# Gate tiles ordered by channel half and activated in halves, with a new timetable, in a Mamba-and-experts layer on one core

## The chip, the cores and the metric

The kernel runs on one core of a Trainium2 chip. The metric is the device time of one execution in microseconds (us), the median of three runs. Five engines work at once and meet only through semaphores: TensorE (PE, with its weight loads, PEld, beside it), VectorE (DVE), ScalarE (ACT), GpSimd (POOL) and SyncE (SP), which here only issues DMAs.

## The reference, cut to what matters

The input is 4 batches of 256 steps with 512 features. All arithmetic is in float32.

```
xn   = layernorm(x)
u, gate = split(xn @ W_in.T)                    # 1024 channels each
u    = silu(conv4(u) + conv_b)                  # causal, 4 taps, per channel
dt, B, C = split(u @ Wx.T, [32, 48])            # 32, 16, 16; each rms-normalised
delta = softplus(dt @ Wdt.T + dt_bias)
state = exp(delta * A) * state + delta * u * B  # 16 states a channel, over 256 steps
y    = sum(state * C) + u * D_param
s    = (y * silu(gate)) @ W_out.T
g    = silu(expert(xn))                         # 1 of 8 experts a token, the arg max of gate logits
out  = x + s * g
```

## The kernel before, in words

A *unit* is 128 channels of one batch; there are 32, eight to a batch (`JT`). A *chunk* is 4 of the 16 states of a unit over its 256 steps, a tile of 128 x 1024; there are 128, four to a unit, numbered `q`. A *pair* is two units.

For a chunk, ACT writes exp(delta x A) into one of two PSUM tiles (`dA`, line 641, four instructions). DVE multiplies w = delta x u by B (the *product*, `st<-wp,bb`, line 849) two chunks ahead, and runs the recurrence as a scan (line 860). POOL multiplies the states by C (line 538). PE sums the states of a unit into the PSUM tile `yp` by transposing matmuls (line 1067, `sum_states`), two chunks behind. Six state tiles go round (`R_STATE`), so a product waits for the sum of the chunk six before it. For the units in `POOLED_UNITS`, the second chunk's product is made by POOL (line 529), three chunks ahead, in place of DVE.

Around this stands everything else, cut into tasks of two letters: `U` `UA` `UC` `SU` (projection, its eviction, convolution, silu of a pair), `X`...`XN` (B, C and dt of a batch and their norm), `D` `DX` `DE` `DP` `DW` `DM` (delta of a pair and w = delta x u; `DM` copies w to PSUM for DVE), `G` `GA` `SG` (gate projection by tile of 128 steps x 512 channels, its copy into `gt` by ACT at line 753, its silu by ACT at line 777), `Y` (y times gate, line 1034, DVE), `B` `BA` (transposing it), `LG` `CH` `RT` `RO` `RP` `SC` (logits, choice, ranking and places of the tokens by expert, scatter), `XT` `XA` `E` `EV` (an expert tile: transpose, copy, matmuls, eviction on DVE at line 1039), `FG` `SF` (gathering expert rows and their silu), `O` `OM` `OA` `OP` and the like (output projection and residual).

The order is written by hand. `AT` gives each task the chunk `q` in which it stands; `FIRST` ranks the tasks within one `q`. Every engine walks through the same plan and issues its own parts, each engine strictly in order: in `q`, ACT first writes the exponentials of chunk q+1, DVE scans chunk q and makes the product of chunk q+2, POOL multiplies chunk q by C, PE sums chunk q-2 (ahead of the tasks, except when that is the first chunk of a unit, and then behind them), and then come the tasks. A `silu` needs another function table on ACT than `exp`; each run of adjacent silu tasks has a table load ahead and one behind (line 682). The first 27 lines of the plan, up to chunk 1, are spelled out in `timetable`. Two PSUM tiles (`mp`) serve all other matmul groups in turn; a group waits until the group before it in its tile has been evicted.

Gate tiles are numbered g = 0 to 3. In the kernel before, tiles 0 and 1 hold the two channel halves of the first 128 steps, and 2 and 3 those of the other 128. `SG` of a batch waits for all four and treats 128 x 2048 in one instruction, and each `Y` of the batch waits for it. The first batch's tiles 0, 1 and 2 are split into single matmul steps between other work (`SPLIT_GATES`); 0 and 1 go to the spare PSUM tile `yp`, and 2 shares the stretch with the logits `LG`.

Of the kernel before, what the change touches and what calls it, by code (L numbers as in the profile page):

```python
# [30 lines left out]
TT = TOKENS // P  # L31
# [8 lines left out]
GJ = 4  # L40
# [51 lines left out]
POOLED_UNITS = (3, 4, 5, 6, 7, 8, 10, 11, 12, 13, 14, 16, 17, 18, 19, 20, 21, 22, 23, 24, 26, 29, 30, 31)  # L92
B_LOAD_AT = ((28, 27, 28, 30), (25, 26, 26, 27), (28, 25, 27, 29))
AT = {
# [43 lines left out]
}  # L138

FIRST = ("UA", "OQ", "FG", "OA", "OP", "XP", "XR", "XM", "XN", "E", "RO", "O", "DP", "BE", "OM", "UC", "D", "SU",  # L140
         "EV", "OF", "X", "CH", "G", "DE", "GA", "OL", "BL", "DW", "BA", "XT", "SC", "B", "U", "DM", "RT", "OR",
         "Y", "DX", "XA", "XS", "RP")
# [3 lines left out]
SPLIT_GATES = ((0, 0), (0, 1), (0, 2))  # L146


def tasks_of(kind):
# [14 lines left out]
    if kind in ("O", "OM"):  # L164
        return [(kind,) + t for t in halves]
    if kind == "OA":
        return [(kind, b, tt) for b, tt, h in halves if h]
# [6 lines left out]
    count = {"Y": UNITS, "B": PAIRS - 1, "BA": PAIRS - 1, "SG": BATCHES, "SF": BATCHES - 1, "SC": TT}.get(kind, 2)  # L174
# [3 lines left out]
def timetable():  # L178
    at = {q: [] for q in range(-1, LAST + 1)}

    def put(q, *task):
# [13 lines left out]
    at[1] = [("TA", 7), ("GA", 0, 1), ("LG", 4), ("LG", 5), ("G", 0, 2), ("LG", 6), ("GP", 0, 2, 1), ("LG", 7), ("GP", 0, 2, 2),  # L195
             ("GP", 0, 2, 3)]
    at[2] = [("GA", 0, 2)]
# [4 lines left out]
    for q in range(3, LAST + 1):  # L202
        at[q].sort(key=lambda t: FIRST.index("SU" if t[0] in ("SG", "SF") else t[0]))
# [62 lines left out]
def ssm_moe_program(nc, x, w_u, w_g, chan, w_x, w_dt, norm_w, gate_b, gate_w, exp_w, exp_b, w_out, consts, out):  # L266
# [6 lines left out]
    with ctx:  # L273
# [343 lines left out]
        def _(act):  # L617
# [73 lines left out]
            for q, tasks in PLAN:  # L691
# [11 lines left out]
                for at, t in enumerate(tasks):  # L703
# [44 lines left out]
                    if t[0] == "GA":  # L748
                        _, b, g = t
                        if b >= 2:  # L750
                            act.wait_ge(y_taken, JT * (b - 1))
                        tt, col = divmod(g * GW, CHAN)
                        nc.scalar.activation(gt[:, b % 2, tt, col:col + GW], m[:, 0:GW],
                                             ACT.Copy).then_inc(freed["G"], 1)
# [18 lines left out]
                    if t[0] == "SG":  # L773
                        b = t[1]
                        act.wait_ge(freed["G"], GJ * (b + 1))
                        g = gt[:, b % 2, :, :].rearrange("p t c -> p (t c)")
                        nc.scalar.activation(g, g, ACT.Silu).then_inc(silu_g, 1)  # L777
# [42 lines left out]
        def _(dve):  # L820
# [145 lines left out]
            for q, tasks in PLAN:  # L966
# [13 lines left out]
                for t in tasks:  # L980
# [45 lines left out]
                    if t[0] == "Y":  # L1026
# [4 lines left out]
                        dve.wait_ge(silu_g, b + 1)  # L1031
# [30 lines left out]
        def _(pe):  # L1062
# [27 lines left out]
            def gate_piece(m, b, g, k):  # L1090

                tt, col = divmod(g * GW, CHAN)
                at = (TB * b + tt) * P
                return mm(m[:, 0:GW], xnt[:, k, at:at + P], wg[:, k, col:col + GW], k == 0, k == KT - 1)
# [217 lines left out]
```

## Time and profile before

| | us |
|---|---|
| median of 3 runs | 528.17 (527.38 to 529.56) |
| the profiled execution | 531.28 |
| its span, first to last instruction | 529.5 |
| DVE busy | 490.3 |
| POOL busy | 423.0 |
| ACT busy | 375.3 |
| PE busy | 443.4, at a mean granted clock of 0.929 |

The span is what the profiler saw between the first and the last instruction; 1.8 us of the profiled execution lie around it. Busy times are sums over an engine's instructions. Up to about 47 us the kernel starts up, from there to 519 us it runs chunk after chunk, and the last 10 us are the tail.

### The profile page before, as it was taken

How to read it: one execution, taken by the hardware profiler on the slowest of the kernel's cores; microseconds unless marked ns; L12 is line 12 of the kernel's file. 1: busy time of each engine (PE TensorE's matmuls, PEld its weight loads, DVE VectorE, ACT ScalarE, POOL GpSimd, SP SyncE). 2: the span in 40 equal slices, each digit the busy share in tenths (PEclk: the TensorE clock that was granted, in tenths of full speed). 3: DMA queues.
4: the chain of work that ended last, by engine and by line, in shares of the span. 5: the costliest groups of instructions: out<-in, count | busy, mean ns of one | idle time of the engine just before them, and what ended most of it. 6: DMA issues, size and time to landing. Idle time of an engine off the chain costs nothing. (4 is left out here: it accounts for less than half of the span.)

```text
span 529.5 us, 7039 instructions
## 1 busy us (share of the span) xinstructions
PE 443.4 (84%) x2192; PEld 323.5 (61%) x2192; DVE 490.3 (93%) x472; ACT 375.3 (71%) x809; POOL 423.0 (80%) x221
## 2 busy tenths in 40 slices
PE   6999986899879989989886698989769655765996
PEld 4857665556546757566656575767558544664764
DVE  3779789989989999999999989999999999999994
ACT  1565786577998756587999758676997756986550
POOL 1027539999949668899879989999889999899993
PEclk9998997999999999999997897999997877878999
DMA  8629402757237790436027500002005402200002
GB/s 268 268 76 392 190 10 110 230 218 268 91 132 267 288 355 25 163 136 246 15 57 278 202 4 0 21 0 81 20 22 171 147 22 59 59 2 0 22 21 78
DMA packets 21476, 66.38 MB, mean 125 GB/s; under 512 B 2784, under 2 KB 3040, under 8 KB 19264
## 3 DMA queue, kind: packets, MB, share of 16 engines
q1 hardware_dynamic: 18336, 57.02, 30.6%
q0 software_dynamic: 2256, 8.13, 4.3%
q10 hardware_dynamic: 848, 0.79, 0.5%
q8 instruction: 17, 0.28, 0.2%
q14 instruction: 19, 0.16, 0.1%
HBM read 53.74 MB, written 12.19 MB: 125 GB/s over the span
## 5 line engine op out<-in xcount | busy, mean ns | idle before, releaser
L538 POOL TENSOR_TENSOR st<-st,cb 128x1024 f32<-128x1024 f32 x127 | 297.8, 2363 | 40.5 <-DVE st L860 29.0
L860 DVE TENSOR_TENSOR_SCAN st<-dA,st 128x1024 f32<-128x1024 f32 x128 | 290.2, 2278 | 4.2 <-ACT dA L641 3.5
L641 ACT ACTIVATE dA<-dl,ch 128x255 f32<-128x255 f32 x512 | 212.5, 465 | 53.7 <-DVE st L860 53.6
L1067 PE MATMUL yp<-cst,st 128*128 128x128 f32 x1024 | 139.8, 293 | 19.1 <-POOL st L538 18.8
L1067 PEld LDWEIGHTS yp<-cst,st 128*128 128x128 f32 x1024 | 127.7, 153 | 30.0 <-POOL st L538 24.2
L849 DVE TENSOR_TENSOR st<-wp,bb 128x1024 f32<-128x1024 f32 x103 | 123.5, 1200 | 2.5 <-PE yp L1067 0.9
L1064 PE MATMUL mp<-shared,yd 128*128 128x256 f32 (+1 forms) x224 | 62.4, 433 | 4.2 <-DVE fg L1047 2.6
L1064 PE MATMUL mp<-wg,xnt 128*128 128x512 f32 x112 | 58.3, 666 | 3.4 <-ACT yd L764 2.5
L529 POOL TENSOR_TENSOR st<-wsb,bb 128x1024 f32<-128x1024 f32 x24 | 56.7, 2363 | 0.0
L1064 PE MATMUL mp<-shared,xgt 128*128 128x512 f32 x120 | 54.3, 596 | 0.9 <-DVE yr L1039 0.5
L1064 PEld LDWEIGHTS mp<-shared,yd 128*128 128x128 f32 x224 | 44.4, 205 | 15.8 <-issue 4.8
L1064 PE MATMUL mp<-xnt,wu 128*128 128x256 f32 x224 | 50.7, 381 | 0.4 <-DVE yr L1039 0.3
L1064 PEld LDWEIGHTS mp<-xnt,wu 128*128 128x128 f32 x224 | 41.9, 190 | 8.2 <-issue 1.3
L1064 PEld LDWEIGHTS mp<-wg,xnt 128*128 128x128 f32 x112 | 22.6, 214 | 27.6 <-issue 23.0
L894 DVE SCALAR_TENSOR_TENSOR ur<-mp,ch,ur 128x255 f32<-128x255 f32 (+2 forms) x84 | 33.8, 474 | 3.0 <-ACT ur L730 3.0
L1064 PEld LDWEIGHTS mp<-shared,xgt 128*128 128x128 f32 x120 | 21.6, 190 | 23.3 <-issue 22.4
L1067 PE MATMUL yp<-cst,ud 128*128 128x128 f32 x64 | 14.2, 306 | 20.3 <-DVE ygt L1034 20.3
L551 POOL TENSOR_TENSOR rstd<-mv,half 128x1 f32<-128x1 f32 x8 | 5.3, 668 | 30.6 <-DVE mv L877 30.6
L682 ACT ACT_TABLE_LOAD x23 | 29.5, 1283 | 0.4
L730 ACT ACTIVATE ur<-mp,ch 128x256 f32<-128x256 f32 x28 | 14.2, 556 | 19.4 <-PE mp L1064 19.4
L1067 PEld LDWEIGHTS yp<-cst,ud 128*128 128x128 f32 x64 | 8.3, 154 | 30.8 <-issue 28.3
L567 POOL TENSOR_TENSOR dl<-dl,spx 128x512 f32<-128x512 f32 x15 | 19.1, 1275 | 7.2 <-ACT spx L816 7.2
(129 smaller groups left out, 402.7 us busy)
## 6 DMA issues: line engine op xcount, KB each, us to landing
shared<-in_exp_w SPq DMA_DIRECT2D x15, 1024.0 KB, 5.3
bb<-bc_by_state SPq DMA_DIRECT2D x16, 512.0 KB, 4.7
cb<-bc_by_state SPq DMA_DIRECT2D x16, 512.0 KB, 6.0
tokens_by_expert<-xr POOLq DMA_DIRECT2D x1, 3840.0 KB, 14.4
fg<-tokens_by_expert SPq DMA_DIRECT2D x15, 256.0 KB, 5.6
ebr<-in_exp_b SPq DMA_DIRECT2D x15, 256.0 KB, 6.4
expert_rows<-yr SPq DMA_DIRECT2D x15, 256.0 KB, 2.2
shared<-in_x SPq DMA_DIRECT2D x8, 256.0 KB, 8.5
```

The costliest lines, as they stand in the source:

```text
L529: nc.gpsimd.tensor_tensor(state(q), wsb[:, (i % 2) * STEPS:(i % 2 + 1) * STEPS].unsqueeze(1).broadcast_to([P, NC, STEPS]), bb[:, c * CW:(c ...
L538: nc.gpsimd.tensor_tensor(st[:, q % R_STATE, :], st[:, q % R_STATE, :], cb[:, c * CW:(c + 1) * CW], ALU.mult).then_inc(cm_done, 1)
L551: nc.gpsimd.tensor_tensor(rstd[:, t[1]:t[1] + 1], mv[:, t[1], 1:2], half[:, 0:1], ALU.pow).then_inc(rstd_done, 1)
L567: nc.gpsimd.tensor_tensor(d, d, spx[:, :], ALU.add).then_inc(delta_done, 1)
L641: last = nc.scalar.activation(dA[q % 2][:, n * STEPS + 1:(n + 1) * STEPS], dl[:, i % R_DELTA, 1:STEPS], ACT.Exp, scale=ch[:, j, at:at + 1])
L682: nc.scalar.preload_act_table_set(name)
L730: last = nc.scalar.activation(ur[:, (2 * p + h) % R_U, :], m[:, h * STEPS:(h + 1) * STEPS], ACT.Identity, scale=ch[:, j, TAPS - 1:TAPS], b ...
L849: nc.vector.tensor_tensor(state(q), w[:, (i % 2) * STEPS:(i % 2 + 1) * STEPS].unsqueeze(1).broadcast_to([P, NC, STEPS]), rows.rearrange("p ...
L860: nc.vector.tensor_tensor_scan(st[:, q % R_STATE, :], dA[q % 2][:, :], st[:, q % R_STATE, :], 0.0, ALU.mult, ALU.add).then_inc(scan_done, 1)
L894: ins = nc.vector.scalar_tensor_tensor(out=o[:, k:STEPS], in0=m[:, h * STEPS:(h + 1) * STEPS - k], scalar=ch[:, j, TAPS - 1 - k:TAPS - k], ...
L1064: return nc.tensor.matmul(o, l, r, start=start, stop=stop, skip_group_check=True)
L1067: return nc.tensor.matmul(o, src, ident, is_transpose=True, start=start, stop=stop, skip_group_check=True)
```

## The change

Five things change together.

1. Gate tiles are numbered by channel half: tiles 0 and 1 hold the first 512 channels of both step tiles, and 2 and 3 the other 512. `SG` becomes two tasks for each batch, each over 128 x 2 x 512, and the `Y` of the first four units of a batch waits for the first alone. The copy `GA` into the buffer of the batch two before waits for four of that batch's units at a time.
2. Of the first batch, tiles 0 and 1 stay where they were (`G 0,1` is now the lower half of the second 128 steps). Tile 2 leaves the stretch of the logits and goes to chunk 5, tile 3 goes from chunk 4 to chunk 6. The last four logits stand without gate steps between them.
3. `POOLED_UNITS` has 25 units where it had 24: unit 1 is added, 24 becomes 25, and 26 becomes 28.
4. Every list of `AT`, the order `FIRST` and the chunks at which B is reloaded (`B_LOAD_AT`) have new numbers.
5. Tasks in chunk 2 are sorted by `FIRST` too.

```
-POOLED_UNITS = (3, 4, 5, 6, 7, 8, 10, ..., 23, 24, 26, 29, 30, 31)
-B_LOAD_AT = ((28, 27, 28, 30), (25, 26, 26, 27), (28, 25, 27, 29))
+POOLED_UNITS = (1, 3, 4, 5, 6, 7, 8, 10, ..., 23, 25, 28, 29, 30, 31)
+B_LOAD_AT = ((28, 27, 29, 30), (26, 27, 30, 31), (29, 29, 29, 31))
-    "UA": (5, 7, 7, 22, 33, 37, 40, 53, 66, 81, 83, 83),
+    "UA": (5, 5, 7, 22, 33, 37, 40, 52, 68, 81, 83, 83),
-    "G": (4, 5, 9, 11, 19, 34, 36, 41, 51, 70, 72, 78, 81),
-    "SG": (6, 25, 57, 88),
+    "G": (5, 6, 10, 10, 10, 18, 34, 36, 41, 50, 70, 75, 77, 81),
+    "SG": (2, 7, 23, 25, 57, 57, 89, 95),
...
-SPLIT_GATES = ((0, 0), (0, 1), (0, 2))
+SPLIT_GATES = ((0, 0), (0, 1))
...
-    at[1] = [("TA", 7), ("GA", 0, 1), ("LG", 4), ("LG", 5), ("G", 0, 2), ("LG", 6), ("GP", 0, 2, 1), ("LG", 7), ("GP", 0, 2, 2),
-             ("GP", 0, 2, 3)]
-    at[2] = [("GA", 0, 2)]
+    at[1] = [("TA", 7), ("GA", 0, 1), ("LG", 4), ("LG", 5), ("LG", 6), ("LG", 7)]
...
-                            act.wait_ge(y_taken, JT * (b - 1))
-                        tt, col = divmod(g * GW, CHAN)
+                            act.wait_ge(y_taken, JT * (b - 2) + JT // 2 * (g // TB + 1))
+                        tt, col = g % TB, g // TB * GW
...
-                        b = t[1]
-                        act.wait_ge(freed["G"], GJ * (b + 1))
-                        g = gt[:, b % 2, :, :].rearrange("p t c -> p (t c)")
+                        _, b, h = t
+                        act.wait_ge(freed["G"], GJ * b + TB * (h + 1))
+                        g = gt[:, b % 2, :, h * GW:(h + 1) * GW]
                         nc.scalar.activation(g, g, ACT.Silu).then_inc(silu_g, 1)
...
-                        dve.wait_ge(silu_g, b + 1)
+                        dve.wait_ge(silu_g, 2 * b + 1 + j // (JT // 2))
```

On PE, from the last four logits (`gw`) to the second gate tile of the first batch after them, before and then now (`wg` is the gate projection, `wdt` the delta of a pair, `wu` the projection of a pair):

```order
L1064 MATMUL mp<-gw,xnt 128x8 x8
L1064 MATMUL mp<-wg,xnt 128x512
L1064 MATMUL mp<-gw,xnt 128x8 x4
L1064 MATMUL mp<-wg,xnt 128x512 x2
L1067 MATMUL yp<-cst,ud 128x128 x2
L1067 MATMUL yp<-cst,st 128x128 x16
L1064 MATMUL mp<-nt,wdt 128x256 x2
L1064 MATMUL mp<-xnt,wu 128x256 x8
L1067 MATMUL yp<-cst,st 128x128 x8
L1064 MATMUL mp<-wg,xnt 128x512 x4
```

```order
L1064 MATMUL mp<-gw,xnt 128x8 x16
L1064 MATMUL mp<-nt,wdt 128x256 x2
L1067 MATMUL yp<-cst,ud 128x128 x2
L1067 MATMUL yp<-cst,st 128x128 x16
L1064 MATMUL mp<-xnt,wu 128x256 x16
L1067 MATMUL yp<-cst,st 128x128 x8
L1064 MATMUL mp<-fg,cst 128x64 x2
L1067 MATMUL yp<-cst,st 128x128 x8
L1064 MATMUL mp<-wg,xnt 128x512 x8
```

The gate steps between the logits are gone, the delta and the projections of the next pairs have moved up, and two whole gate tiles (x8) stand behind the ranking of the tokens (`mp<-fg,cst`).

On ACT, from the first pair of exponentials after the copy of gate tile 1 (`gt<-yp`), before and then now:

```order
L753 ACTIVATE gt<-yp 128x512
L641 ACTIVATE dA<-dl,ch 128x255 x4
L753 ACTIVATE gt<-mp 128x512
L641 ACTIVATE dA<-dl,ch 128x255 x4
L651 ACTIVATE ud<-ur,ch 128x256
L799 ACTIVATE spx<-mp,ch 128x256 x2
```

```order
L753 ACTIVATE gt<-yp 128x512
L641 ACTIVATE dA<-dl,ch 128x255 x4
L682 ACT_TABLE_LOAD
L777 ACTIVATE gt<-gt 128x2x512
L682 ACT_TABLE_LOAD
L641 ACTIVATE dA<-dl,ch 128x255 x4
L651 ACTIVATE ud<-ur,ch 128x256
L641 ACTIVATE dA<-dl,ch 128x255 x4
```

Where ACT waited for gate tile 2 (`gt<-mp`), it now has two table loads and the silu of the first channel half; after that come the exponentials of chunk 4.

On PE in chunks 8 to 12, now (the second batch's first three gate tiles, `wg` x12, stand in one row ahead of the first `B`, `mp<-cst,ygt`, and of the sums of unit 2; before, they stood in chunks 5, 9 and 11 with sums between them):

```order
L1064 MATMUL mp<-nt,wdt 128x256 x2
L1067 MATMUL yp<-cst,st 128x128 x8
L1064 MATMUL mp<-wg,xnt 128x512 x12
L1067 MATMUL mp<-cst,ygt 128x128 x4
L1067 MATMUL yp<-cst,ud 128x128 x2
L1067 MATMUL yp<-cst,st 128x128 x24
L1067 MATMUL mp<-cst,fg 128x128 x4
```

The sums of chunk 8 (`yp<-cst,ud` and the first of `yp<-cst,st`) are behind all three tiles in PE's order.

## Rows read from the trace of the kernel before

**Rows 1.** Page, part 1: each engine's busy us (share of span) and instructions.

```profile
PE 443.4 (84%) x2192; PEld 323.5 (61%) x2192; DVE 490.3 (93%) x472; ACT 375.3 (71%) x809; POOL 423.0 (80%) x221
```

**Rows 2.** Page, part 5: count, then busy us, mean ns, idle before and its releaser.

```profile
L860 DVE TENSOR_TENSOR_SCAN st<-dA,st 128x1024 f32<-128x1024 f32 x128 | 290.2, 2278 | 4.2 <-ACT dA L641 3.5
L641 ACT ACTIVATE dA<-dl,ch 128x255 f32<-128x255 f32 x512 | 212.5, 465 | 53.7 <-DVE st L860 53.6
...
L849 DVE TENSOR_TENSOR st<-wp,bb 128x1024 f32<-128x1024 f32 x103 | 123.5, 1200 | 2.5 <-PE yp L1067 0.9
...
L529 POOL TENSOR_TENSOR st<-wsb,bb 128x1024 f32<-128x1024 f32 x24 | 56.7, 2363 | 0.0
...
L682 ACT ACT_TABLE_LOAD x23 | 29.5, 1283 | 0.4
```

**Rows 3.** Windows: stretch, us, busy (x) of PE, PEld, DVE, ACT, POOL; clock, DMA.

```profile
46.90:85.00 38.10, 35.22 (x159) 24.69 (x159) 33.56 (x56) 24.36 (x49) 20.71 (x12) 0.91 0.39 152
85.00:120.00 35.00, 28.95 (x129) 17.79 (x128) 31.94 (x22) 23.70 (x55) 34.22 (x18) 0.90 0.57 196
120.00:162.00 42.00, 37.68 (x182) 25.42 (x181) 39.21 (x37) 38.08 (x73) 33.03 (x16) 0.96 0.47 170
162.00:300.00 138.00, 120.53 (x596) 83.27 (x594) 133.97 (x115) 109.20 (x237) 115.54 (x56) 0.98 0.51 185
300.00:400.00 100.00, 85.62 (x440) 65.81 (x441) 98.41 (x91) 75.65 (x165) 92.61 (x46) 0.93 0.08 25
400.00:518.80 118.80, 87.98 (x466) 72.30 (x465) 116.74 (x81) 79.71 (x181) 113.75 (x57) 0.84 0.20 60
```

**Rows 4.** Timeline of DVE, 46 to 85 us: start, us, instruction, [idle before <- releaser].

```profile
57.81 2.29 DVE L860 TENSOR_TENSOR_SCAN st<-dA,st 128x1024 f32<-128x1024 f32 x1 [1.57 <-ACT dA L641]
...
61.80 2.29 DVE L860 TENSOR_TENSOR_SCAN st<-dA,st 128x1024 f32<-128x1024 f32 x1 [0.58 <-ACT dA L641]
...
65.59 2.43 DVE L894 SCALAR_TENSOR_TENSOR ur<-mp,ch,ur 128x255 f32<-128x255 f32 x6 [0.38 <-ACT ur L730]
...
74.75 0.42 DVE L1034 TENSOR_TENSOR ygt<-yp,gt 128x256 f32<-128x256 f32 x1 [1.25 <-ACT gt L777]
```

**Rows 5.** Timeline of ACT at three places.

```profile
55.63 0.60 ACT L753 ACTIVATE gt<-mp 128x512 f32<-128x512 f32 x1 [6.94 <-PE mp L1064]
...
377.19 1.04 ACT L783 ACTIVATE fg<-fg 128x1024 f32<-128x1024 f32 x1
...
389.20 1.92 ACT L777 ACTIVATE gt<-gt 128x2048 f32<-128x2048 f32 x1
```

**Rows 6.** Timeline of POOL at two places.

```profile
77.46 1.11 POOL L590 DMA_INDIRECT tokens_by_expert<-shared,slot  x1 [8.29 <-DVE ek L958]
...
478.13 2.36 POOL L538 TENSOR_TENSOR st<-st,cb 128x1024 f32<-128x1024 f32 x1 [0.95 <-DVE st L860]
```

**Rows 7.** Timeline of PE: steps of gate tiles, each matmul in two parts.

```profile
51.86 3.73 PE L1064 MATMUL mp<-wg,xnt 128*128 128x512 f32 x4
...
90.17 5.00 PE L1064 MATMUL mp<-wg,xnt 128*128 128x512 f32 x8
...
97.75 3.60 PE L1064 MATMUL mp<-wg,xnt 128*128 128x512 f32 x8
```

**Rows 8.** Windows of PE alone: stretch, us, busy, granted clock, DMA.

```profile
52.00:56.00 4.00, 4.00 (x11) 0.57 1.02 394
...
88.00:92.00 4.00, 3.60 (x11) 0.50 0.17 66
```

**Rows 9.** Timeline of DVE, later places where it waited.

```profile
109.82 0.69 DVE L1039 TENSOR_TENSOR yr<-mp,ebr 128x512 f32<-128x512 f32 x1 [1.58 <-PE mp L1064]
...
159.07 4.47 DVE L860 TENSOR_TENSOR_SCAN st<-dA,st 128x1024 f32<-128x1024 f32 x2 [0.99 <-ACT dA L641]
...
312.19 2.43 DVE L894 SCALAR_TENSOR_TENSOR ur<-mp,ch,ur 128x255 f32<-128x255 f32 x6 [1.36 <-ACT ur L730]
...
410.00 1.23 DVE L849 TENSOR_TENSOR st<-wp,bb 128x1024 f32<-128x1024 f32 x1 [0.80 <-DMA bb<-bc_by_state]
```

More of the change, by code:

```diff
@@ L89 @@
 SUM = 2
-POOLED_UNITS = (3, 4, 5, 6, 7, 8, 10, 11, 12, 13, 14, 16, 17, 18, 19, 20, 21, 22, 23, 24, 26, 29, 30, 31)
-B_LOAD_AT = ((28, 27, 28, 30), (25, 26, 26, 27), (28, 25, 27, 29))
+POOLED_UNITS = (1, 3, 4, 5, 6, 7, 8, 10, 11, 12, 13, 14, 16, 17, 18, 19, 20, 21, 22, 23, 25, 28, 29, 30, 31)
+B_LOAD_AT = ((28, 27, 29, 30), (26, 27, 30, 31), (29, 29, 29, 31))
 AT = {
[22 rows of a table removed]
[22 rows of a table added]
     "CH": (3,),
     "RT": (4,),
[19 rows of a table removed]
-}
-FIRST = ("UA", "OQ", "FG", "OA", "OP", "XP", "XR", "XM", "XN", "E", "RO", "O", "DP", "BE", "OM", "UC", "D", "SU",
-         "EV", "OF", "X", "CH", "G", "DE", "GA", "OL", "BL", "DW", "BA", "XT", "SC", "B", "U", "DM", "RT", "OR",
-         "Y", "DX", "XA", "XS", "RP")
[19 rows of a table added]
+}
+FIRST = ("CH", "E", "UC", "BL", "DE", "DP", "X", "FG", "OR", "UA", "XP", "SU", "RO", "D", "G", "XT", "DM", "OA",
+         "OQ", "OL", "RP", "XN", "U", "XS", "BE", "XR", "OM", "O", "GA", "DW", "OP", "B", "DX", "XM", "RT", "EV",
+         "BA", "SC", "Y", "XA", "OF")
 LAST = CHUNKS + SUM + 3
-SPLIT_GATES = ((0, 0), (0, 1), (0, 2))
+SPLIT_GATES = ((0, 0), (0, 1))
 def tasks_of(kind):
@@ L165, in tasks_of @@
         return [(kind,) + t for t in halves]
+    if kind == "SG":
+        return [(kind, b, h) for b in range(BATCHES) for h in range(2)]
     if kind == "OA":
@@ L173, in tasks_of @@
         return [(kind, 1), (kind, 0)]
-    count = {"Y": UNITS, "B": PAIRS - 1, "BA": PAIRS - 1, "SG": BATCHES, "SF": BATCHES - 1, "SC": TT}.get(kind, 2)
+    count = {"Y": UNITS, "B": PAIRS - 1, "BA": PAIRS - 1, "SF": BATCHES - 1, "SC": TT}.get(kind, 2)
     return [(kind, n) for n in range(count)]
@@ L200, in timetable @@
             put(q, *task)
-    for q in range(3, LAST + 1):
+    for q in range(2, LAST + 1):
         at[q].sort(key=lambda t: FIRST.index("SU" if t[0] in ("SG", "SF") else t[0]))
@@ L1090, in gate_piece @@
             def gate_piece(m, b, g, k):
-                tt, col = divmod(g * GW, CHAN)
+                tt, col = g % TB, g // TB * GW
                 at = (TB * b + tt) * P
```

72 rows, old and new, of the table AT are left out of this document.

## The prediction, written before the changed kernel ran

> **What bounds the kernel now.** I began with the page's busy times: DVE works 490.3 of 529.5 us [rows 1], and most of it is one pattern, a scan of 2.28 us for every chunk and a product of 1.20 us for four chunks in five [rows 2]. So the time is DVE's work plus DVE's idle time, and a change can win only by taking work off DVE or by closing its gaps. Next I cut the span into stretches and took DVE's busy time from each length [rows 3]. Idle between 46.9 and 518.8 us are 4.5, 3.1, 2.8, 4.0, 1.6 and 2.1 us, 18.1 in all. The gaps are thick early (4.5 in 38 us) and thin late (2.1 in 119 us). What lies ahead of 46.9 us and the last 10.7 us come in the same order as before, so I leave both alone. Then I read in DVE's timeline which instruction ended each larger gap [rows 4, 9], and on the engine named there what it had stood behind [rows 5 to 7]. ACT waits for DVE 53.6 us in total [rows 2], so it is ahead on the average, and what hurts is ACT or PE standing behind one long job.
>
> **The change, part by part.** The sum is made against the profiled execution, 531.28 us, 3.11 above the median of 528.17; the differences are carried over to the median as they are.
>
> *The extra product on POOL.* DVE makes one of its products less: -1.2 us [rows 2]. POOL gets 2.36 us more, at chunk 2. It has cover there: POOL later stands 8.29 us in front of the scatter, until the tokens' places are known [rows 6]. Without that cover it would cost up to 2.36.
>
> *46.9 to 85 us.* Four gaps: 1.57, 0.58, 0.38 and 1.25, together 3.8 [rows 4]; the rest of the 4.5 is small change between the ranking's steps, which stays. The first three come from one wait: ACT's copy of gate tile 2 stood 6.94 us until 55.63, because PE had the tile's steps between the logits, and the exponentials of chunk 4 stood behind it [rows 5]. Now ACT, free at 55.63 - 6.94 = 48.7, loads a table, does half a silu (1.04 as for the other 128 x 1024 silu [rows 5]) and loads the table back: 3.6 us. With 4 x 0.465 of exponentials [rows 2] it is done at 54.2. DVE wants them at 57.81 - 1.57 = 56.2 before, now 1.2 less: 55.0. That is 0.8 in hand. The fourth gap was the first Y waiting for the whole gate; its half is now ready some 20 us ahead. New: projection U 6 stands on PE behind gate tiles 2 and 3, and its convolution on DVE can come to wait for it, by my count of PE's order (two tiles and a projection of 3.6 us each from the end of the second convolution of the pair before) by 0.6. Sum -3.2, from -3.8 to -2.0. The ranking ends about 6.5 us earlier than 77.46 [rows 6]: 3.8 of gaps, 1.2 of product and 3.9 of a scan, a product and a Y now behind it, less a convolution of 2.43 [rows 9] now ahead of it. So POOL begins the scatter at about 71.
>
> *85 to 120 us.* The 3.1 idle us are mostly DVE waiting for an expert tile, as 1.58 at 109.82 [rows 9]; there matmul and eviction stood in the same chunk or one apart. The first two evictions now come a chunk after their matmuls, with 3.5 us (2.28 and 1.20) of room each, and POOL, through which the tokens come, runs 6.5 us earlier. I let all 3.1 go. New: three gate tiles of the second batch in one row on PE at chunk 10, and the sum of chunk 8 behind them, for which DVE's product of chunk 14 waits. Count: POOL scatters five times from 71 (about 6.4), multiplies chunks 6 and 7 by 82; PE sums chunk 7 by 83, does three tiles of 3.60 [rows 7] by 93.8, a transposition and the sum by 95.8. DVE, counted on from 71 in scans and products, comes to that product at about 95.3: a wait of 0.5. But a tile that follows a pause of PE took 5.00 in place of 3.60 [rows 7], with a granted clock of 0.50, the 1.2 GHz level, there [rows 8]. The wait is then 1.9, and I take that, since a pause lies ahead of this row too. Were all 24 steps at that level, 3.73 for four [rows 7], the row would last 22.4, and the wait would be 12.1. Sum -1.2, from -2.6 to +9.0.
>
> The Trainium skill, page "TensorE: Matmul & The Clock Gate", section "HAM oscillation — how this bites in real kernels", says that a pause puts the array back to half clock and advises keeping the matmuls of a loop in one unbroken row, so that this is paid once. By that rule one row of three tiles pays 1.4 once, which is the 1.9. The 48 to 56 us stretch does not quite agree: PE was never idle at 52 to 56 and still had 0.57 [rows 8].
>
> *120 to 162 us.* The norm of B and C, 2.8 idle, 0.99 of it DVE waiting for ACT [rows 9]. ACT loaded six tables there around four silus of pairs and one of a gate. Now the four silus and half a gate share one pair of loads, the other half has a pair of its own, and the last step of the norm has moved a chunk behind the step it waits for: one pair of loads less, 2.6 us [rows 2]. Walking ACT and DVE through chunks 22 to 26 leaves one wait of about 0.3. I take -2.4, from -2.8 to 0.
>
> *162 to 300 us.* 4.0 idle in small pieces. One expert tile's matmuls and one pair's activation move a chunk ahead of what waits for them. Against that, the last expert transposition now stands on PE ahead of the sum of chunk 51 and waits for the convolution of chunk 53. I take -0.7, from -3 to +2.
>
> *300 to 400 us.* Of 1.6 idle, 1.36 is one convolution waiting for its projection's eviction, both in chunk 66 [rows 9]; they are now two chunks apart: -1.4. New: at chunk 81 ACT has the exponentials, a softplus, the eviction and a silu with its two loads in one chunk, and the convolution of the same chunk waits about 0.6; around chunk 86 a silu, SF and two loads make the scan wait about 1.0. Sum +0.2, from -1.4 to +3.
>
> *400 to 518.8 us.* The product that waited 0.80 for B [rows 9]: its slice was third in SP's order and is now first, so -0.8. POOL gets unit 28's product at chunk 110, after giving up unit 26's. It waited 0.95 for DVE at 478.13, so it had caught up there [rows 6]; now it may not, and PE's last sums then come later. I take +0.5, from 0 to 2.4.
>
> *ACT's loads.* 24 become 30, 6 x 1.283 = 7.7 us more [rows 2]. I cost them at nothing except where named; the 53.6 us that ACT waits for DVE hide them.
>
> The sum: -1.2 -3.2 -1.2 -2.4 -0.7 +0.2 -0.3 = -8.8. The profiled execution comes to 522.5, the median to **519.4**.
>
> **The rivals.**
>
> *The gaps come back elsewhere.* The table moves some 200 dates at once, and I walked only the parts where a row showed a wait. If as many new waits of a half to one and a half us arise as are closed, only the product is won: 528.17 - 1.2 = 527.0. For it: each gap is small, and the order before had only 2.1 us of them in its last 119 [rows 3], hard to better. Against: the early ones have a cause that the change removes outright.
>
> *PE at 1.2 GHz through all three tiles.* The wait at product 14 is 12.1 in place of 1.9: 519.4 + 10.2 = 529.6. For it: 0.57 at 52 to 56 while PE was busy [rows 8]. Against: a full tile at 97.75 took 3.60, seven us after the slow one [rows 7]. It decides as soon as the row ends later than 93.3, and from there us for us.
>
> *Silu halves standing alone hold up the scan.* This is the case that ends slower. Six groups (chunks 2, 7, 25, 57, 89, 95) are one gate silu, or both halves, with two loads, between the exponentials of two chunks. A chunk lasts 3.48 on DVE, the exponentials 1.86, so ACT has 1.62 a chunk; a group takes 2 x 1.283 + 1.04 = 3.61. If ACT reaches each without a lead, each costs 1.99, six cost 11.9: 519.4 + 11.9 = 531.3. For it: the 0.99 at 159.07 followed such a group [rows 9]. Against: a longer one at 389.20 [rows 5], in a stretch of which the convolution at 312.19 has 1.36 of 1.6 idle us [rows 9, 3]. It decides where ACT's lead over DVE is under 2 us.
>
> **How the numbers follow.** The forecast has 0.66, the returning gaps 0.16, the slow clock 0.10, the lone silus 0.08. The forecast's own range is 515.5 to 523.5: above it, one or two walks wrong; below, the 1.9, the 1.6 and the 0.5 that I added not arising. For the whole, 513.5 to 527 reaches the returning gaps and leaves out the other two. A measurement here can tell 0.5%, 2.6 us, from no change, so faster means under 525.5 and slower over 530.8. Faster: 0.66 and half of the weaker forms of the first rival, 0.74. Same: 0.18. Slower: the lone silus, 0.08.
>
> **What would show it.** DVE's products count 102 in the trace in place of 103. The step by step reading is right if DVE has no gap over 0.3 us between 53 and 60 us, if POOL's scatter begins at 70 to 72 us, and if between 85 and 162 us DVE idles about 2 us in place of 5.9. The sum is wrong if DVE's idle time between 47 us and the last scan is still above 15 us; then the gaps have come back. A gap of over 4 us before product 14, near 95 us, with a granted clock near 0.5 there, is the second rival; gaps ended by ACT's exponentials right behind chunks 2, 7, 25, 57, 89 and 95 are the third. If the last sums of PE come over 2 us after the last scan's end plus what they did before, POOL's late product was undersized.

## The result and the profile after

| | before | after | ratio, 95% interval |
|---|---|---|---|
| first comparison (4 and 4 runs) | 528.87 | 522.50 | 0.9882 [0.9855, 0.991] |
| second (17 and 5) | 529.37 | 521.35 | 0.9842 [0.9824, 0.9861] |
| third (11 and 6) | 529.29 | 522.30 | 0.9866 [0.9845, 0.9887] |

The changed kernel is 6.4, 8.0 and 7.0 us faster at the medians; 8.8 was forecast. The first profiled executions differ by more, 531.28 to 521.21, or 10.1 us. That difference turned out to matter, so both kernels were profiled again: before once more (527.89 us), after twice more (523.62 and 523.90 us). In the text, *after* is the changed kernel.

The first page of after, part 1 and part 5, answers to [rows 1, 2]:

```profile
PE 436.5 (84%) x2192; PEld 318.9 (61%) x2192; DVE 488.2 (94%) x471; ACT 383.3 (74%) x819; POOL 424.9 (82%) x222
...
L860 DVE TENSOR_TENSOR_SCAN st<-dA,st 128x1024 f32<-128x1024 f32 x128 | 289.6, 2271 | 0.3 <-ACT dA L641 0.3
```

DVE has one instruction less, 102 products for 103. ACT has six table loads and four activations more, 8.0 us of work. DVE waited 4.2 us in front of its scans in the first profile of before, and 0.3 in this one (1.9 and 1.3 in the later profiles). DVE's stretches, in the columns of [rows 3] with DVE's busy time alone, first of the first profile of after:

```profile
46.90:85.00 38.10, 36.74 (x58) 0.96 0.47 179
85.00:120.00 35.00, 33.56 (x25) 1.00 0.60 208
120.00:162.00 42.00, 40.90 (x37) 1.00 0.54 185
162.00:300.00 138.00, 134.72 (x116) 0.94 0.49 176
300.00:400.00 100.00, 98.31 (x89) 0.98 0.11 35
400.00:508.00 108.00, 107.54 (x75) 0.85 0.15 50
```

And two stretches of the second profile of before:

```profile
46.90:85.00 38.10, 35.81 (x57) 0.95 0.43 166
...
300.00:400.00 100.00, 99.51 (x91) 0.95 0.09 29
```

Length less busy time is DVE's idle time. The stretches are cut by time and not by work, so after, which runs ahead, has slightly later work in each; the sum suffers less from this than a single row. In all five profiles:

| stretch, us | before, 2 profiles | after, 3 profiles | difference of means | forecast |
|---|---|---|---|---|
| 46.9 to 85 | 4.54, 2.29 | 1.36, 2.66, 2.72 | -1.2 | -3.2 |
| 85 to 120 | 3.06, 2.47 | 1.44, 1.26, 1.60 | -1.3 | -1.2 |
| 120 to 162 | 2.79, 2.84 | 1.10, 1.09, 1.10 | -1.7 | -2.4 |
| 162 to 300 | 4.03, 4.02 | 3.28, 3.17, 3.08 | -0.8 | -0.7 |
| 300 to 400 | 1.59, 0.49 | 1.69, 2.67, 2.67 | +1.3 | +0.2 |
| 400 to 508 | 2.06, 2.21 | 0.46, 1.02, 1.00 | -1.3 | -0.3 |

With the product, -1.2, the means add up to -6.3; the mean spans (527.8 and 521.1) differ by 6.7. Both lie at the lower end of what the medians say, 6.4 to 8.0.

### The profile page after: what moved, and what is told of

It is laid out like the page before. It is cut to its first block and busy times, and to the rows that moved or that the text cites. A ratio compares the mean times of both kernels' runs of the same rounds, so it can differ in the third digit from the quotient of the medians.

```text
span 519.4 us, 7049 instructions
## 1 busy us (share of the span) xinstructions
PE 436.5 (84%) x2192; PEld 318.9 (61%) x2192; DVE 488.2 (94%) x471; ACT 383.3 (74%) x819; POOL 424.9 (82%) x222
## 5 line engine op out<-in xcount | busy, mean ns | idle before, releaser
L1067 PEld LDWEIGHTS yp<-cst,st 128*128 128x128 f32 x1024 | 126.1, 152 | 32.8 <-POOL st L538 28.9
L849 DVE TENSOR_TENSOR st<-wp,bb 128x1024 f32<-128x1024 f32 x102 | 121.7, 1194 | 2.9 <-PE yp L1067 1.4
L529 POOL TENSOR_TENSOR st<-wsb,bb 128x1024 f32<-128x1024 f32 x25 | 59.0, 2358 | 0.0
L1064 PE MATMUL mp<-wg,xnt 128*128 128x512 f32 x112 | 50.7, 599 | 2.9 <-DVE ur L894 1.5
L1064 PEld LDWEIGHTS mp<-wg,xnt 128*128 128x128 f32 x112 | 20.4, 190 | 27.4 <-issue 22.2
L1064 PE MATMUL mp<-nt,wdt 32*128 32x256 f32 x62 | 19.4, 435 | 7.8 <-DVE fg L1047 4.2
```

The source lines that it names most:

```text
L529: nc.gpsimd.tensor_tensor(state(q), wsb[:, (i % 2) * STEPS:(i % 2 + 1) * STEPS].unsqueeze(1).broadcast_to([P, NC, STEPS]), bb[:, c * CW:(c ...
L849: nc.vector.tensor_tensor(state(q), w[:, (i % 2) * STEPS:(i % 2 + 1) * STEPS].unsqueeze(1).broadcast_to([P, NC, STEPS]), rows.rearrange("p ...
L1064: return nc.tensor.matmul(o, l, r, start=start, stop=stop, skip_group_check=True)
L1067: return nc.tensor.matmul(o, src, ident, is_transpose=True, start=start, stop=stop, skip_group_check=True)
```

## The experiments

### Both kernels again

> The kernel before once more, unchanged, for a second profile and its time beside the others. T1 (the gain is what DVE's idle time in the first profile of before says, 10.1 us between the profiled executions): this second profile has the same 18.1 us of DVE idle between 46.9 and 518.8 us, within 1 us, stretch by stretch (4.5, 3.1, 2.8, 4.0, 1.6, 2.1). T2 (part of it belonged to that one execution, whose 531.28 us was 3.1 above the median): the late stretches, 162 to 519 us, idle 2 to 4 us less in this profile, and the execution is nearer 528.

529.09 us (12 runs), 1.0005 [0.9985, 1.0025]. Neither theory holds as stated: idle time went by 3.8 us (14.3 in place of 18.1), but most of it early. The late stretches of the second profile idle as in the first, except one: the convolution at 312.19 that had waited 1.36 [rows 9] waits 0.26. But two early gaps are gone too: [rows 4] at 57.81 and 61.80, 2.15 us together, have no counterpart. PE and ACT in that profile, in the same place:

```profile
50.70 1.96 PE L1064 MATMUL mp<-wg,xnt 128*128 128x512 f32 x4
...
52.70 0.60 ACT L753 ACTIVATE gt<-mp 128x512 f32<-128x512 f32 x1 [3.58 <-PE mp L1064]
```

The same four half-steps that took 3.73 at a clock near the 1.2 GHz level [rows 7, 8] took 1.96, with a granted clock of 1.00 from 50 to 54. PE had worked without a pause from 38 us on in both executions. ACT stood 3.58 us behind them in place of 6.94 [rows 5], and its lead covered that.

> The changed kernel once more, unchanged. T1: 10 us faster than before. T2: 6 to 7 us faster, and a second profile whose DVE idle time between 47 us and the last scan is 10 to 12 us in place of 9.3, the additions standing as waits that the first profile did not have (1.4 at the second expert tile, 0.7 at product 20 and 0.6 at the convolution of chunk 7 stay in both).

> The changed kernel a third time, unchanged, beside the three kernels that follow: about 522 us, and again the wait of DVE at the third expert tile (1.26 and 1.44 us in the two profiles so far), with PE waiting about 1.0 us for that tile's weights and bias.

521.35 and 522.30 us, with 11.9 and 12.2 us of DVE idle time up to 508 us, about as T2 has it. In both profiles PE is at the lower level from 50 to 56 us (0.50), as in the first profile of before (0.55), and DVE still has no gap over 0.3 us between 53 and 60: what the change took out there is a dependence on the clock. It did not take out the lower clock itself. In all eleven profiles here of kernels with the last logits in one row (after and those built on it), the granted clock falls to between 0.50 and 0.57 for at least 2 us between 50 and 54 us. Of the three profiles with gate steps between the logits (before twice, and the rest alone, below) it fell in one. Whether the row of logits brings this about was not tested. A later wait came in its place, and one more in a stretch that the first profile of after had free:

```profile
65.49 2.43 DVE L894 SCALAR_TENSOR_TENSOR ur<-mp,ch,ur 128x255 f32<-128x255 f32 x6 [1.02 <-ACT ur L730]
...
328.61 0.43 PE L1067 MATMUL yp<-cst,ud 128*128 128x128 f32 x2 [1.97 <-DVE ygt L1034]
328.86 3.58 PE L1067 MATMUL yp<-cst,st 128*128 128x128 f32 x16
...
338.57 2.29 DVE L860 TENSOR_TENSOR_SCAN st<-dA,st 128x1024 f32<-128x1024 f32 x1 [0.97 <-ACT dA L641]
```

The rows are of the second profile of after. The first is the convolution after projections that ran at the lower clock. At 328.86 the 16 steps of sums follow a pause of 1.97 us and take 3.58; the gate tile behind them is late, ACT's copy of it too, and a scan waits 0.97. The third profile has the same. In the first profile the same steps follow the same pause, 1.96 us, at a granted clock of 1.00, and no scan waits:

```profile
328.26 1.91 PE L1067 MATMUL yp<-cst,st 128*128 128x128 f32 x16
```

### The first part alone, the rest alone

```
# first part: product of unit 1, halves, table up to chunk 21; from chunk 22 on as before
+POOLED_UNITS = (1, 3, ..., 23, 24, 26, 29, 30, 31)
+    "SG": (2, 7, 25, 25, 57, 57, 88, 88),
+    rank = FIRST if q < 22 else FIRST_LATE        # FIRST of after, then of before
...
# the rest: up to chunk 21 as before, tile 2 between the logits
+POOLED_UNITS = (3, 4, ..., 23, 25, 28, 29, 30, 31)
+    "SG": (6, 6, 23, 25, 57, 57, 89, 95),
...
```

> Only the first part of the change: gate tiles by channel half, tiles 2 and 3 of the first batch moved down, the product of unit 1 on POOL, and the new table up to chunk 21; from chunk 22 on the table, the silus, the B loads and the POOL units of before. Forecast's terms: -1.2 for the product, -3.2 for 46.9 to 85 us, -1.6 measured (-1.2 forecast) for 85 to 120 us: about 6.0 us faster than before, 522.9. If the median's 6.4 us come nearly all from here, the rest of the table is worth under 1 us. Rival, the gaps come back later: under 3 us faster, with new idle time behind 120 us where the old table meets an earlier start.

> Only the rest: the first stretch as before (tile 2 of the first batch between the logits, both silus of a gate together at chunk 6, 24 products on POOL), and from about chunk 22 on the new table, FIRST, B loads and the gate's silus by halves. T1: the idle time taken from 120 us on, 1.7 + 0.75 - 0.1 + 1.6 = about 4 us faster than before, 524.9. T2: 0 to 1 us faster, since late idle time of the first profile of before was partly that execution's own. If both this and the first part alone gain, and their gains add up to more than the whole, the two overlap.

The first part alone: 524.18 us against 529.37, 0.9897 [0.9873, 0.9921], 5.2 us faster. The rest alone: 525.46, 0.9923 [0.9901, 0.9945], 3.9 us faster. Together 9.1, the whole of that comparison 8.0. So both parts gain, the rival of the first (under 3 us) is refuted, and so is T2 of the rest, that the late gaps belonged to one execution. That the two overlap does not follow from 9.1 against 8.0, as each gain is uncertain by about 1.2 us. The rest's 3.9 fits the 4 read from the first profile of each kernel; the means of all five give only 2.5 from 120 us on, and 3.7 for the first part with its product. Why the medians show more than the profiles in both parts stays open. What belonged to one execution were the 2.15 us early and 1.1 of the 1.36 at the convolution.

### One product back on DVE

```
-POOLED_UNITS = (1, 3, 4, 5, ...)
+POOLED_UNITS = (3, 4, 5, ...)
```

> The changed kernel with unit 1's product back on DVE (24 products on POOL). Forecast: DVE has one more instruction of 1.2 us, and no cover, so 1.2 us slower than the changed kernel. Rival, the product costs POOL its 2.36 us later or DVE waits for it: no difference, within 0.5 us.

523.79 us, 0.9893 [0.9855, 0.9931]: 1.8 above the median of all 15 runs of the changed kernel, 522.0. DVE's busy time is 489.6, against 488.2 to 488.8. The 1.2 fits, but with an interval of 2 us each way the time settles neither its size nor the rival.

### A fourth gate tile in the row

```
-    "G": (5, 6, 10, 10, 10, 18, ...
+    "G": (5, 6, 10, 10, 10, 10, ...
-    "GA": (6, 6, 10, 11, 11, 19, ...
+    "GA": (6, 6, 10, 11, 11, 12, ...
```

> The changed kernel with the fourth gate tile of the second batch in the same row as the other three, at chunk 10 (it stood at chunk 18). One more tile of 3.55 us (10.64 us for three) stands on PE ahead of the sum of chunk 8, for which DVE's product of chunk 14 waits. Theory: that sum is already the last to arrive, so the product waits 3 to 3.6 us and the kernel is 2.5 to 3.6 us slower, all tiles at a granted clock of 1.00. Rival 1, there is room ahead of the sum: no wait and no difference, or 0.5 us faster because chunk 18 has one job less. Rival 2, a longer row falls to the 1.2 GHz level: a wait of 7 us or more.

526.29 us, 0.9956 [0.9927, 0.9985]. PE and DVE:

```profile
83.57 14.08 PE L1064 MATMUL mp<-wg,xnt 128*128 128x512 f32 x32
...
99.32 1.23 DVE L849 TENSOR_TENSOR st<-wp,bb 128x1024 f32<-128x1024 f32 x1 [3.35 <-PE yp L1067]
```

The product of chunk 14 waits 3.35, as the theory has it: the third tile had just fitted. All 32 half-steps ran at 1.00. The profiled execution (524.39) is 3.2 above the first of after (521.21), which has the same idle time up to 85 us (1.35 and 1.36). The median is 4.3 above the changed kernel's 522.0, more than the 3.6 expected at most, and the ten runs reach from 523.34 to 529.85. What the others paid beyond the 3.35 was not profiled and stays open.

### Both halves of the first silu together

```
-    "SG": (2, 7, 23, ...    "Y": (6, 11, ...
+    "SG": (7, 7, 23, ...    "Y": (7, 11, ...
```

> The changed kernel with both silu halves of the first batch's gate together at chunk 7, so that the first half no longer comes early, and the first Y one chunk later. Theory: the early half took the wait of 1.25 us off the first Y, so about 1 us slower, with that wait back in front of the first Y near 75 us. Rival: ACT saves one pair of table loads (2.57 us) at chunk 2 and DVE loses nothing, no difference within 0.5 us; then the early half was not what closed the gaps, and moving tile 2 from between the logits was.

529.28 us, 0.9995 [0.997, 1.0021]: about 7 above the changed kernel, where 1 was expected. The whole gain is gone. DVE, PE, ACT and SP of that kernel, in order of time:

```profile
66.63 8.79 PE L1064 MATMUL mp<-wg,xnt 128*128 128x512 f32 x16 [0.80 <-DVE ur L894]
...
80.03 2.43 DVE L894 SCALAR_TENSOR_TENSOR ur<-mp,ch,ur 128x255 f32<-128x255 f32 x6 [2.55 <-ACT ur L730]
...
82.40 0.42 DVE L1034 TENSOR_TENSOR ygt<-yp,gt 128x256 f32<-128x256 f32 x1
...
82.97 0.41 PE L1067 MATMUL yp<-cst,ud 128*128 128x128 f32 x2 [4.10 <-DVE ygt L1034]
...
83.22 4.45 PE L1067 MATMUL yp<-cst,st 128*128 128x128 f32 x24
...
88.76 0.84 ACT L799 ACTIVATE spx<-mp,ch 128x256 f32<-128x256 f32 x2 [2.54 <-PE mp L1064]
...
91.92 2.29 DVE L860 TENSOR_TENSOR_SCAN st<-dA,st 128x1024 f32<-128x1024 f32 x1 [2.25 <-ACT dA L641]
...
112.01 0.67 DVE L1039 TENSOR_TENSOR yr<-mp,ebr 128x512 f32<-128x512 f32 x1
...
113.85 0.35 SPq L454 DMA_DIRECT2D shared<-in_exp_w  x1
...
122.02 6.65 PE L1064 MATMUL mp<-shared,xgt 128*128 128x512 f32 x8 [3.81 <-DMA ebr<-in_exp_b]
...
128.71 0.69 DVE L1039 TENSOR_TENSOR yr<-mp,ebr 128x512 f32<-128x512 f32 x1 [5.50 <-PE mp L1064]
```

The first Y does not wait for its silu, so my reason was too small. But it stands a chunk later, at 82.40 (after: 74.66), behind a convolution that waits 2.55. It empties the PSUM tile `yp`, and PE stands 4.10 us until it is done. The 24 steps behind that pause take 4.45 us, the delta of the next pair is behind them, ACT waits 2.54 for it with the exponentials behind, and DVE's scan waits 2.25. Product 14 then waits 1.69. Then it grows once more: DVE evicts the first expert tile at 112.01, and SP asks for the third tile's weights only behind that eviction. PE waits 3.81 for them and runs the tile at a granted clock of 0.55 in 6.65 us; after has the same steps in 3.67, behind a pause of 1.03. DVE waits 5.50.

The 2.55 is not the edit's alone. The two gate tiles ahead of that projection took 8.79 us, at a granted clock of 0.75 from 68 to 72, where after's took 7.13. The first part alone, which has the early half, had the same in its profile: 8.83, and a convolution that waits 2.25. There the first Y stands early, at 74.30, PE does not pause, and the 24 steps run through:

```profile
79.17 2.78 PE L1067 MATMUL yp<-cst,st 128*128 128x128 f32 x24
```

No scan waits there, and the third expert tile's eviction waits 0.48. So it is the late Y, and not the late convolution, that starts the chain. What the early half buys is an early Y, and the price of a late one is paid on PE, twice. No kernel moved the Y alone.

The Trainium skill, page "TensorE: Matmul & The Clock Gate", section "HAM oscillation — how this bites in real kernels", describes what happens at the third expert tile: a wait for a DMA puts the array back to the slow clock, which the next matmuls pay. The row of 6.65 agrees.

### Two dates by one chunk

```
-    "UC": (5, 5, 7, ...    "EV": (15, 17, 18, ...
+    "UC": (5, 5, 8, ...    "EV": (15, 17, 19, ...
```

> The changed kernel with two dates moved by one chunk: the eviction of the third expert tile from chunk 18 to 19, and the convolution of the third pair from chunk 7 to 8. The two waits of DVE there, 1.44 and 0.57 us, go: 1.5 to 2.0 us faster than the changed kernel. Rival: the waits only hide others behind them (the next expert tile, the silus of chunk 23 that product 20's sum stands behind), no difference within 0.5 us.

521.34 us, 0.9855 [0.9817, 0.9894], not clearly different from the changed kernel's 522.0. Both waits are gone, and others stand in their place:

```profile
85.47 2.29 DVE L860 TENSOR_TENSOR_SCAN st<-dA,st 128x1024 f32<-128x1024 f32 x1 [1.66 <-ACT dA L641]
...
131.35 1.23 DVE L849 TENSOR_TENSOR st<-wp,bb 128x1024 f32<-128x1024 f32 x1 [0.75 <-issue]
```

ACT, behind the same projection's eviction, has two loads and the half silu until 83.8 us, and then the exponentials that this scan wants; in after the convolution stood in that time, and its 0.57 was all that showed. But in this profile too the two gate tiles ahead of that projection ran slow, 8.83 us in place of 7.13, at a granted clock of 0.72 from 68 to 72. Those 1.7 us alone make up the 1.66. So the first row need not come back in every execution. The second is larger than the 0.18 at the same product in after. The time fits the rival better than the 1.5 to 2.0 that was expected, but an interval of 2 us each way does not decide between them.

### The expert loads parted

```
...
-                    sp.wait_ge(filled["E"], k - 1)
-                    sp.wait_ge(freed["E"], k - 1)
+                    sp.wait_ge(filled["E"], k - 1)       # the weights; the bias, with a semaphore
+                                                         # of its own, waits for freed["E"]
-                    if t[0] == "EV": store_expert_tile(..); load_expert_weights(..)
+                    if t[0] == "E":  load_expert_weights(..)
+                    if t[0] == "EV": store_expert_tile(..); load_expert_bias(..)
...
```

> The changed kernel with the loads of an expert tile parted: its weights are asked for as soon as PE has finished the tile two before, and only its bias waits until that tile has been evicted (it had held back both). Theory: the third tile's matmuls waited 1.03 us for the load that stands behind DVE's eviction of the first; they now start 1.0 us earlier, DVE's wait at its eviction falls from 1.44 to about 0.4, and the kernel is about 1 us faster. Rival: the wait is the DMA's own length (5.2 us for the weights in the median) and no order of asking helps, or the room is taken back at product 20: no difference within 0.5 us.

> The kernel with both silu halves of the first gate together at chunk 7, and the loads of an expert tile parted in the same way. That kernel had 10.6 us of new waits, of which 5.50 stood at the third expert tile: a late DVE evicts the first tile late, its load is asked for late, PE waits 3.81 us and then runs the tile at the lower clock, 6.65 in place of 3.67 us. Theory: with the weights no longer behind the eviction, PE does not pause there, the wait of 5.50 falls under 1.5 and the kernel is 4 to 5.5 us faster than with both halves together and the loads as they were (529.3), 524 to 525; what is left above the changed kernel are the waits of 2.55 and 2.25 near 80 and 90 us. Rival: the lateness comes back at the next tile or the norm, under 1.5 us faster.

535.73 us, 1.0111 [1.0086, 1.0136], which is 13.4 above the changed kernel, and 536.59, 1.0137 [1.0113, 1.0162], 7.3 above the kernel with both halves together; both were to win. With both halves together, the local part came as expected: the third tile takes 3.70 in place of 6.65, and its eviction waits 0.69 in place of 5.50. With the loads parted alone only PE's part came: the tile does not wait for its weights, but its eviction waits 2.55, where 0.4 was expected. The price stands in the evictions. The rows are of the kernel with the loads parted alone (its lines lie some ten higher), of SP's queue and DVE:

```profile
116.05 0.35 SPq L454 DMA_DIRECT2D shared<-in_exp_w  x1
...
116.45 0.42 SPq L465 DMA_DIRECT2D expert_rows<-yr  x1
...
122.07 0.69 DVE L1049 TENSOR_TENSOR yr<-mp,ebr 128x512 f32<-128x512 f32 x1 [2.55 <-issue]
...
225.26 0.68 DVE L1049 TENSOR_TENSOR yr<-mp,ebr 128x512 f32<-128x512 f32 x1
...
225.59 6.46 SPq L454 DMA_DIRECT2D shared<-in_exp_w  x2
...
232.10 0.43 SPq L465 DMA_DIRECT2D expert_rows<-yr  x1
...
237.69 0.69 DVE L1049 TENSOR_TENSOR yr<-mp,ebr 128x512 f32<-128x512 f32 x1 [5.13 <-issue]
```

In the table of DMA issues (size, median us from issue to landing) of this kernel:

```profile
expert_rows<-yr SPq DMA_DIRECT2D x15, 256.0 KB, 5.5
```

And of after:

```profile
expert_rows<-yr SPq DMA_DIRECT2D x15, 256.0 KB, 2.0
```

There is one buffer `yr`, so an eviction waits until the store of the one before has landed. At 116 the store stands 0.4 us behind a load of 1 MB in the same queue and itself lands after 5.5 us, where after's store at 106.94, with no load ahead of it, took 2.0: 116.45 + 5.5 = 121.95, and DVE starts at 122.07, at the third tile. At 225 it is worse: the two loads (x2) are ahead of the store in SP's order, the second waits for PE, and the store of the tile evicted at 225.26 goes out at 232.10. DVE's idle time from 85 to 300 us is 16.6, against 5.8 in the third profile of after; waits of 2.55, 1.22 and 5.13 at evictions are 8.9 of it. The wait that looked needless had kept each store ahead of the load.

The Trainium skill, page "DMA: Bandwidth & Descriptors", section "Queues, rings and completion order", says that each DMA engine takes one queue's descriptors in order. The 5.5 agrees with a store that stands behind the load.

### One transposition a chunk earlier as well

```
-    "B": (10, 19, 27, 37, 43, 53, 59, ...
+    "B": (10, 19, 27, 37, 43, 52, 59, ...
```

> The changed kernel with the loads of an expert tile parted, and the transposition of the sixth pair's gated sums (B 5) one chunk earlier, from chunk 53 to 52, ahead of the 3.67 us of the projection to B, C and dt that stand in front of it on PE. Theory: DVE's wait of 1.65 us at the first Y of chunk 54 goes, with the 1.0 of the loads 2.5 us faster than the changed kernel, about 519.5. Rival: the norm of chunks 53 to 55 then waits for the projection instead, only the 1.0 of the loads is won, or nothing.

535.49 us, 1.0119 [1.0089, 1.0149], no better than the 535.73 with the loads parted alone. The Y does not wait any more, but the norm's first step waits 1.75 for the projection that the transposition was put ahead of, and the scans around it 0.44 twice:

```profile
267.56 0.41 DVE L1043 TENSOR_TENSOR ygt<-yp,gt 128x256 f32<-128x256 f32 x1
268.41 2.29 DVE L869 TENSOR_TENSOR_SCAN st<-dA,st 128x1024 f32<-128x1024 f32 x1 [0.44 <-ACT dA L650]
272.45 0.42 DVE L1007 TENSOR_SCALAR sq<-mp 64x256 f32<-64x256 f32 x1 [1.75 <-PE mp L1074]
```

No version here beats the changed kernel beyond the noise.

## Why the prediction was right, and where it was not

**The bound.** Right: the time moved with DVE's work and idle time. With the loads parted, DVE idles 11.7 us more between 46.9 and 508 us than in the third profile of after, and that execution is 12.2 us longer. The product's 1.2 fits what its return cost, 1.8 give or take 2.

**The sum.** 8.8 was forecast, 6.4 to 8.0 came, inside the forecast's own range of 515.5 to 523.5. Part of that is luck: the first stretch gave 2.0 less than its term, and the errors of the last two, +1.1 and -1.0, cancel. The sign named for a wrong sum, over 15 us of idle time, could not have told: after has 9.3, 11.9 and 12.2, but the second profile of before has 14.3 as well.

**46.9 to 85 us.** The term that was mis-sized: -3.2 forecast, from -3.8 to -2.0, and -1.2 over the means of the profiles. The mechanism held; in after there is no gap over 0.3 between 53 and 60, and the scatter begins at 71.73 in the first profile (70 to 72 was given), and at 72.51 and 72.70 in the others:

```profile
49.45 1.28 ACT L682 ACT_TABLE_LOAD   x1
50.74 1.06 ACT L777 ACTIVATE gt<-gt 128x1024 f32<-128x1024 f32 x1
51.82 1.28 ACT L682 ACT_TABLE_LOAD   x1
53.11 1.67 ACT L641 ACTIVATE dA<-dl,ch 128x255 f32<-128x255 f32 x4
...
71.73 1.11 POOL L590 DMA_INDIRECT tokens_by_expert<-shared,slot  x1 [5.82 <-DVE ek L958]
...
78.96 2.43 DVE L894 SCALAR_TENSOR_TENSOR ur<-mp,ch,ur 128x255 f32<-128x255 f32 x6 [0.57 <-ACT ur L730]
```

The first four rows are ACT's, then one of POOL and one of DVE. ACT went as walked: free at 49.4, done with the silu's 3.6 us at 53.1; the 0.57 was forecast as 0.6. But 2.15 of the 3.8 that I let go are gaps of an execution in which PE ran at the lower clock. I had that clock in [rows 8] and used it for the changed kernel's risk, not to ask whether the old gaps were there every time. Nor did I ask what that clock would do to the new order: in two of after's three profiles a convolution now waits 1.0 at 65 us behind projections at the lower clock.

**85 to 120 us.** -1.3 for -1.2, by errors that cancel. Product 14 did not wait at all. In before, the tile that took 5.00 came after a pause of PE of 2.68 us:

```profile
88.41 1.97 PE L1067 MATMUL yp<-cst,st 128*128 128x128 f32 x8 [2.68 <-POOL st L538]
```

I put such a pause ahead of the new row, and there is none over 0.7 us in the 10 us ahead of it, so the 1.4 was not paid. The other 0.5 of the 1.9 was not paid since DVE comes to the product at 95.95, 0.65 later than counted. PE and DVE of after:

```profile
82.71 1.09 PE L1067 MATMUL yp<-cst,st 128*128 128x128 f32 x8 [0.17 <-POOL st L538]
83.64 10.64 PE L1064 MATMUL mp<-wg,xnt 128*128 128x512 f32 x24
...
95.95 1.23 DVE L849 TENSOR_TENSOR st<-wp,bb 128x1024 f32<-128x1024 f32 x1
...
115.19 3.67 PE L1064 MATMUL mp<-shared,xgt 128*128 128x512 f32 x8 [1.03 <-DMA ebr<-in_exp_b]
...
118.90 0.69 DVE L1039 TENSOR_TENSOR yr<-mp,ebr 128x512 f32<-128x512 f32 x1 [1.44 <-PE mp L1064]
```

The second rival, PE at 1.2 GHz through the row, did not come: 1.00 there, and 10.64 for 24 half-steps is 3.55 a tile. Not foreseen was the last row: moving the first eviction a chunk later moves SP's request for the third tile's weights too. A moved step's DMAs count, and here I counted the first two evictions only.

**120 to 162 us.** -1.7 for -2.4. The main wait that remains is the sum of chunk 20, 0.69, behind a projection that waits for the silus; the walk had 0.3 in another place.

**162 to 300 us.** -0.8 for -0.7: the size as forecast, but not by the wait that I named. The last expert transposition does not wait there. DVE waits at the first Y of chunk 54, since the transposition of an earlier pair that must go first stands on PE behind the 3.67 us of the projection to B, C and dt (253.34 to 257.0):

```profile
257.73 0.42 DVE L1034 TENSOR_TENSOR ygt<-yp,gt 128x256 f32<-128x256 f32 x1 [1.65 <-PE mp L1067]
```

The small gaps of before are mostly gone, which pays for it. That these two come to the forecast's size is luck.

**300 to 400 us.** +1.3 for +0.2. The 1.36 at the convolution was not there in the second profile of before, so 1.1 of the gain was one execution's, and two profiles of after have the 0.97 told above. The 0.6 at chunk 81 did not come. At chunk 86 the forecast 1.0 came, as a product of 1.04 and a scan of 0.30 behind two silus with their loads:

```profile
372.49 1.23 DVE L849 TENSOR_TENSOR st<-wp,bb 128x1024 f32<-128x1024 f32 x1 [1.04 <-issue]
374.02 2.29 DVE L860 TENSOR_TENSOR_SCAN st<-dA,st 128x1024 f32<-128x1024 f32 x1 [0.30 <-ACT dA L641]
```

**400 us on.** -1.3 for -0.3. The wait for B went, as forecast (it was in both profiles of before, 0.80 and 0.94); two more waits of 0.36 and 0.45 near 458 and 471 us went unforeseen, while a new one of 0.54 to 0.57 at a Y stands in two profiles of after. POOL's late product, sized at +0.5, cost nothing that the profiles show: PE's last sums end 2.4 us after the last scan, before and after.

**The table loads.** Costed at nothing and right as a whole: ACT works 8.0 us more and DVE waits less for it. The third rival needed waits of DVE for the exponentials behind chunks 2, 7, 25, 57, 89 and 95; none of after's three profiles has one over 0.3. Even both halves in one place, 4.6 us with their loads, stopped no scan by themselves; a late Y and the pauses of PE behind it did.

**The gaps that come back.** This rival holds in part. Of the change itself: idle time fell from 16.2 to 11.1 us on the mean, but new waits stand at the third expert tile, at chunk 54 and at chunk 86, each over 1 us. And of further changes: the two dates and the transposition each won their wait, and the time did not fall clear of the noise.

## What to carry to other kernels

Take two profiles before you add up gaps: a gap that hangs on TensorE's clock is there in one execution and not in the next. When a step that frees a buffer moves, follow the DMA that waits for it and what stands behind that DMA in its queue; a wait that looks needless may keep a short store ahead of a long load. Splitting a long ScalarE job can pay, even at the price of two more table loads, where it lets a step that empties a shared PSUM tile come early: here the late step made TensorE pause, and the work behind the pause ran at the lower clock.

## What was not expected of the hardware

- One and the same stretch of PE work, the four gate half-steps near 51 us, took 3.73 us in one execution and 1.96 in another of the same kernel, at granted clocks near 0.5 and of 1.00, with PE busy without a break from 38 us on in both. In two executions of after, the same sixteen 128x128 steps near 328 us took 3.58 and 1.91 behind the same pause of just under 2 us.
- A store of 256 KB that follows a load of 1 MB in one queue landed 5.5 us after its issue, in place of 2.0.
- Four gate tiles in one row, 14.08 us, ran wholly at 1.00.
